# Order of the first loads, of a clearing and of the output weights, and sixteen extra transposes on TensorE, in a two-layer attention and expert kernel

## The edit

ScalarE issues the load of w0 only when the first 512 rows have landed. GpSimd clears v0 only when VectorE has scaled the rows of the first turn. TensorE transposes the identity sixteen times, into PSUM that nothing reads, after the identity has landed and ahead of the rows. wo1 is loaded in eight parts of 256 KB, one in each of blocks 2 to 9 and behind that block's load and store in the queue, in place of one load of 2 MB ahead of them at block 2; the first projection of layer 1 waits for all eight parts.

```diff
--- before.py
+++ after.py
@@ -91,6 +91,9 @@
 W0V = W1O
 W0S = W0F
 assert W0V + HPQ * CT * D <= WCOLS and W0F + E0 * EW <= (NH1 - 2) * HW and E1 * EW <= WCOLS
+
+
+WARM = 4
 
 
 def w1_head(h):
@@ -1497,7 +1500,7 @@
 
             def project(pp):
                 if pp == 0:
-                    pe.wait_ge(wo1_loaded, 16)
+                    pe.wait_ge(wo1_loaded, 16 * PAIR1)
                     pe.wait_ge(lg1_copied, TILES)
                 pe.wait_ge(ogT_ready.sem, ogT_ready.at(t, pp + 1))
                 for hh in range(2):
@@ -2260,13 +2263,13 @@
             for b in range(RINGX):
                 load_block(b)
             for b in range(NB0):
-                if b == 2:
-                    sp.wait_ge(y_copied, 1)
-                    sp.dma_start(weights[:, W1O:WCOLS], A["wo1"]).then_inc(wo1_loaded, 16)
                 if b + RINGX < NB0:
                     load_block(b + RINGX)
                 if b >= 2:
                     store_block(b - 2)
+                if 2 <= b < 2 + PAIR1:
+                    a = 2 * (b - 2) * D
+                    sp.dma_start(weights[:, W1O + a:W1O + a + 2 * D], A["wo1"][:, a:a + 2 * D]).then_inc(wo1_loaded, 16)
             store_block(NB0 - 2)
             store_block(NB0 - 1)
             for pp in range(1, PAIR1):
@@ -2332,6 +2335,7 @@
             pool.memset(ones_r[:, :].bitcast(F32), 1.0).then_inc(pow_rows, 1)
             pool.wait_ge(pow_rows, 5)
             norm0.pool_all(pool, 0)
+            pool.wait_ge(norm0.xn_ready.sem, norm0.xn_ready.at(0, CT))
             pool.memset(v0, 0.0).then_inc(pow_rows, 1)
             pool.wait_ge(consts_loaded, NCONST)
             pool.wait_ge(s2_upper, 1)
@@ -2461,6 +2465,7 @@
 
         @block.scalar
         def _(act):
+            act.wait_ge(x_first, 16)
             act.dma_start(weights[:, W0Q:W0F], A["w0"]).then_inc(w0_loaded, 16)
             norm0.act_all(act, 0)
             act.wait_ge(bias_done, 1)
@@ -2486,6 +2491,9 @@
         @block.tensor
         def _(pe):
             pe.wait_ge(first_loaded, 16 * len(first_loads))
+
+            for n in range(4 * WARM):
+                pe.transpose(ps[:, 7, (n % 4) * P:(n % 4 + 1) * P], ident[:, :], ident[:, :])
             norm0.pe_all(pe, 0)
             pe.wait_ge(w0_loaded, 16)
             pe_attention0(pe)
```

## What the kernel has to compute

```python
x = L0_attn_hidden_states                      # 8 x 256 x 256, f32
xn = layernorm(x)
s = attention0(xn)      # 32 heads of 8, causal softmax: q, k, v, output weights w0
g = silu(experts0(xn))  # 8 experts, top 2, plus a shared one
x = x + s * g
xn = layernorm(x)
s = attention1(xn)      # 16 heads of 128, 64 slots each, output weights Wo (wo1)
g = silu(experts1(xn))  # 16 experts, top 4, plus a shared one
x = x + s * g
```

## Where the time went without the edit

| | before |
|---|---|
| time, median of 3 runs | 1906.38 us (1905.06 to 1911.1) |
| profiled execution: time, span | 1910.86 us, 1909.0 us |
| TensorE matmul busy, share of the span | 1774.0 us, 93% |
| VectorE, ScalarE, GpSimd busy | 1268.0, 908.8, 857.1 us |
| mean granted clock of TensorE | 0.974 |
| share of TensorE in the chain that ended last | 78% |
| first transposes of rows on TensorE begin at | 15.59 us |
| w0 load: issue to landing | 6.0 us |
| load of the other 1,536 rows: issue, to landing | 10.15 us, 10.8 us |
| write of wo1 to SBUF issued at | 375.54 us |

### Profiler output for the unedited kernel

One profiled execution on the slowest core, in us unless ns is written; L12 is line 12 of the kernel. 1 busy time (PEld: TensorE's weight loads), 2 busy tenths in 40 slices (PEclk: granted clock), 3 DMA queues, 4 the chain that ended last, 5 costly groups with the idle time before them and its releaser, 6 DMA issues.

```text
span 1909.0 us, 34158 instructions
## 1 busy us (share of the span) xinstructions
PE 1774.0 (93%) x11310; PEld 1403.9 (74%) x11310; DVE 1268.0 (66%) x2787; ACT 908.8 (48%) x2986; POOL 857.1 (45%) x943
## 2 busy tenths in 40 slices
PE   5999989899879999999999999999999998999976
PEld 3666666577657877888878888788888885777644
DVE  4888898634576788877667667667666763444456
ACT  2777777534334444454545544444444443444322
POOL 2011014200565655666767667667676761000255
PEclk8999999999999999999999999999999998999988
DMA  6874543232420000000000000000001233333333
GB/s 218 276 256 142 204 134 114 93 113 89 163 89 7 1 12 2 4 3 14 22 13 18 20 15 20 15 12 23 13 12 45 84 106 117 108 106 106 100 113 110
DMA packets 103684, 148.39 MB, mean 78 GB/s; under 512 B 11776, under 2 KB 84608, under 8 KB 100960
## 3 DMA queue, kind: packets, MB, share of 16 engines
q1 hardware_dynamic: 94160, 119.94, 19.5%
q0 software_dynamic: 9216, 25.18, 3.9%
q10 hardware_dynamic: 144, 1.05, 0.1%
HBM read 81.64 MB, written 64.49 MB: 77 GB/s over the span
## 4 chain that ended last, share of the span: by engine, by line
PE 78%; DVE 10%; issue 5%; POOL 3%; ACT 2%; DMA 2%; another core or an unknown queue 0%; SPq 0%; DVEq 0%; ACTq 0%; POOLq 0%
PE ps L1419 12%; PE ps L1434 9%; PE ps L1506 5%; PE ps L1952 5%; PE ps L1460 5%; PE ps L705 4%; PE ps L1448 3%; PE ps L1447 3%; PE ps L1446 3%; PE ps L959 2%; PE ps L1441 2%; PE ps L1969 2%; PE ps L1971 2%; PE ps L724 2%; PE ps L1980 2%
## 5 line engine op out<-in xcount | busy, mean ns | idle before, releaser
L1419 PE MATMUL ps<-work,weights 128*128 128x256 f32 x1024 | 248.9, 386 | 1.2 <-DVE work L1692 1.1
L1434 PE MATMUL ps<-split 128*128 128x512 f32 x768 | 227.7, 418 | 0.0
L1419 PEld LDWEIGHTS ps<-work,weights 128*128 128x128 f32 x1024 | 186.8, 192 | 23.9 <-DVE work L1692 1.7
L1834 POOL TENSOR_TENSOR work<-work,rope 128x512 f32<-128x512 f32 x128 | 164.7, 1287 | 54.0 <-ACT work L1607 54.0
L2147 POOL DMA_INDIRECT work<-yg,work x64 | 62.8, 982 | 243.8 <-DMA yg<-work 207.6
L1840 POOL TENSOR_TENSOR work<-work 128x512 f32<-128x512 f32 x128 | 164.5, 1285 | 5.0
L1434 PEld LDWEIGHTS ps<-split 128*128 128x128 f32 x768 | 130.7, 190 | 24.8
L827 DVE COPY work<-ps 128x384 f32<-128x384 f32 x256 | 129.7, 547 | 19.8 <-PE ps L705 19.5
L810 ACT ACTIVATE work<-ps,work 128x128 f32<-128x128 f32 x256 | 94.5, 369 | 84.3 <-DVE work L907 73.6
L705 PE MATMUL ps<-ident,work 128*128 128x128 f32 x768 | 115.0, 281 | 17.5 <-DVE work L827 15.6
L1506 PE MATMUL ps<-weights,work 128*128 128x256 f32 x512 | 124.7, 388 | 2.5 <-ACT work L1663 2.5
(11 more groups left out here) (240 smaller groups left out, 4458.6 us busy)
## 6 DMA issues: line engine op xcount, KB each, us to landing
heads_by_part<-split SPq DMA_DIRECT2D x64, 256.0 KB, 3.9
split<-heads_by_part SPq DMA_DIRECT2D x64, 256.0 KB
work<-xg SPq DMA_DIRECT2D x118, 128.0 KB
yg<-work SPq DMA_DIRECT2D x118, 128.0 KB, 1.7
xg<-work SPq DMA_DIRECT2D x13, 1024.0 KB, 5.9
weights<-in_w SPq DMA_DIRECT2D x8, 1024.0 KB, 6.2
weights<-in_f SPq DMA_DIRECT2D x8, 1024.0 KB, 5.1
weights<-in_f SPq DMA_DIRECT2D x8, 608.0 KB, 4.7
```

The source lines that it names most:

```text
L1419: last = pe.matmul(ps[:, 2, which * SEQ:(which + 1) * SEQ], w1(h, (which * KC + kc) * P, P), xT[:, kc, :], start=kc == 0, stop=kc == KC - 1)
L1434: last = pe.matmul(ps[:, 3, :], x1_split[:, xp, kc, c * P:(c + 1) * P], w_vg[:, n % 2, wp, kc, :], start=i == 0, stop=i == KC * len(TERMS) ...
L1834: pool.tensor_tensor(qk[:, h % 4, :, :], raw[:, h % 2, :, :], rope[:, 0, :].unsqueeze(1).broadcast_to([P, 2, SEQ]), ALU.mult).then_inc(rot ...
```

## Expected

The prediction saw TensorE standing still in two places, the chain at the start and the blocks behind wo1's load. 1.5 + 3.2 + 2 + 6.1 = 12.8 us, less about 1 us, gave 1894.5 us, between 1889 and 1900.

## Timing with the edit

About level: a run takes 0.4% less time than it did.

| | before | after |
|---|---|---|
| time, median of 22 runs each | 1908.84 us (1902.67 to 1916.92) | 1900.01 us (1894.21 to 1909.78) |
| ratio, 95% interval | | 0.996 (0.9947 to 0.9972) |
| profiled execution: time, span | 1910.86, 1909.0 us | 1900.07, 1898.2 us |
| mean granted clock of TensorE | 0.974 | 0.977 |
| rows landed / rows' first transposes | 7.55 / 15.59 us | 4.74 / 9.51 us |

The kernel became 0.40% faster, which is 5.3 to 10.1 us by the interval. By the two medians it is 8.8 us. 11.8 us were forecast, and the measured time stands 0.01 us above the forecast range.

What follows compares the result with a forecast made beforehand.

Steps and rivals of the forecast that it cites:

- Rows landing earlier with the load of w0 behind them: At the start VectorE waits 7.55 us for rows sharing the DMA engines with w0; w0 behind them gives 1.5 us less.
- The scaling of the rows without GpSimd's clearing beside it: At the start one scaling instruction takes 3.59 us while GpSimd clears; moving the clearing gives back 3.2 us.
- Sixteen transposes that bring TensorE to full speed before the rows: At the start they make the first projections fast; up to 2.7 us to be had, 2 us counted on the chain.
- Scratch writes that meet the load of the other rows: At the start the scratch writes, now earlier, meet that load; about 1 us may go again.
- The wait for a gathered block behind the 2 MB load of the output weights: In the blocks TensorE waits 4.19 us, then runs slowly; 6.1 us are lost, eight small parts give back nearly all.

Runs made afterwards that it cites:

- the run with the long stretch of matmuls: The changed kernel with 48 matmuls of the tile of ones, 128 columns each, in place of the sixteen transposes; 1881.00 us, ratio 0.9842.

## Looking back

### Why the prediction was right in its direction and too large in its size

The main cause of the measured outcome, 0.40% less time, is that TensorE's wait at the start became shorter and one wait between blocks went away. The new order of w0's load and of the clearing brought the first scores from 36.34 to 30.96 us; alone it gave a ratio of 0.9971 (0.9952 to 0.9991). The eight parts of the output weights took away the wait for a gathered block; alone they gave 0.9957 (0.9939 to 0.9974), and in the traces 6.13 us between two blocks. Neither interval of the two parts reaches 1. The transposes of the identity have no part in it that these runs show: without them the ratio to the kernel before was 0.9936 (0.9915 to 0.9957), with them 0.996 (0.9947 to 0.9972), each against the kernel before in its own series.

Point by point, 12.8 us less 1 us were forecast, 1894.5 us in a range of 1889 to 1900; measured were 1900.01 us, by the medians 8.8 us less than before.

- Rows landing earlier with the load of w0 behind them, forecast 1.5 us: right in kind, too small. They landed 2.8 us earlier (4.74 for 7.55 us).
- The scaling of the rows without GpSimd's clearing beside it, forecast 3.2 us: right. The longest scaling fell from 3,586 to 415 ns. The Trainium skill, "SBUF — State Buffer", section "SBUF: two separate sides", says of the port pair of VectorE and GpSimd that it "is an exclusive lock, not a bandwidth split"; the trace agrees, since one instruction of about 0.4 us was held for as long as the 3.50 us clearing ran, and not all four somewhat longer.
- Sixteen transposes that bring TensorE to full speed before the rows, forecast 2 us: this step failed, it gave nothing. They kept TensorE busy for 3.68 us, from 5.20 to 8.88 us. Then came idle gaps of 0.64 us, for the scaling, and 0.77 us, for ScalarE's copy, and the first four projections still took 3.77 us. The size was fair: with TensorE busy for 12.77 us from 1.16 us on, without a gap before the rows, the rows' transposes took 1.04 us for 1.97 and the first four projections 1.97 us for 3.77, 2.7 us in all. What was wrong is that these sixteen would raise the clock; whether they were too few or the gaps behind them too long, no run separates. The Trainium skill, "TensorE: Matmul & The Clock Gate", section "What's actually happening", says that the throttled state is the default and activity releases it; the run with the long stretch of matmuls agrees, by these numbers.
- Scratch writes that meet the load of the other rows, forecast 1 us given back: right in kind. 0.7 us were given back between the rows' transposes (6.08 us ahead) and the first scores (5.38 us ahead). The last of the writes took 4.94 us to land where it was issued as that load landed (22.81 and 22.8 us), and 3.95 and 4.00 us in two profiles where it was issued after that landing: 1.0 us after it with TensorE busy from 1.16 us on, and 8.2 us after it in the kernel before. No run moved that load alone.
- The wait for a gathered block behind the 2 MB load of the output weights, forecast 6.1 us: right in the traces of the changed kernel and of the one with the eight parts alone, against that of the kernel before. But of the 6.1 us read there about 2.2 belonged to one execution. In two other profiles with the 2 MB load in its place the wait was 3.65 and 3.67 us, the clock didn't fall behind it, and it cost 3.9 us. The runs fit the larger price better: with the eight parts alone they were 5.0 to 11.7 us faster than the kernel before. How often the clock falls behind this wait stays open.

The clock that fell in the one and not in the other shows in the stretch of 380 to 395 us (columns: stretch, its length, busy time of TensorE, its weight loads, VectorE, ScalarE and GpSimd, granted clock, DMA share, GB/s), first of the kernel before, then of the same with 48 tiny matmuls at its start:

```profile
380.00:395.00 15.00, 10.81 (x45) 7.79 (x44) 4.02 (x11) 3.93 (x11) 0.00 (x0) 0.89 0.47 157
```
```profile
380.00:395.00 15.00, 11.35 (x57) 8.69 (x56) 5.20 (x15) 4.87 (x14) 0.00 (x0) 1.00 0.57 198
```

So in the one pair of traces the sum came out nearly as forecast, by luck: behind the block wait the changed kernel was 11.9 us ahead, because the rows' landing (1.3 us more than forecast) made up for most of the 2 us of the transposes that gave nothing. The failed step of the sum is these transposes. Without them it comes to 9.8 us, inside the 5.3 to 10.1 us that the runs show. Of the 5.5 us between forecast and measured time 3.0 us are the smaller gain and 2.5 us the starting point: the runs of the same kernel before are over 14 us apart in all (1902.67 to 1916.92), so the 1906.38 us of three runs was no firm ground for a sum of 12 us, and with 22 runs the median was 1908.84 us.

A second step was silent: that what a stage gains in one pair of traces reaches the end of every run. In that pair the lead rose to 12.9 us at 975 us and was 10.4 us at 1390 us. It fell in the loop over sequences, where TensorE stands still four times for about 3 us, 11.8 us in all in the changed kernel and 11.0 us before. Two other kernels with the new order of the first loads lost 2.1 and 2.3 us of lead there, the parts of the output weights alone 0.1 us. With 48 tiny matmuls at the start of TensorE's program those waits vanished, in the kernel before and in the changed one, and neither gained on the other there. What in the new start would lengthen the waits no run shows.

Ahead of the blocks the lead moves with the granted clock. Five profiles with the new order stood within 1.2 us of each other at the first scores and were spread over 7.4 us at 309 us, behind code that is the same in all of them. The one furthest back, the changed kernel with the tiny matmuls in place of its transposes, had a granted clock of 0.95 between 60 and 340 us, where the kernel before with the tiny matmuls had 0.97. In their medians these two differ by 7.9 us.

It stays open whether an earlier start loses something ahead of the blocks in general, or whether these few profiles fell so: eight executions with a spread of 7 us don't tell it.

### What to carry to other kernels

Read a wait's cost from more than one profile when a fall of TensorE's clock stands behind it: the wait itself (4.19, 3.67 and 3.65 us) repeats, the slow stretch after it doesn't always. A large load in a queue that also feeds the running loop can be cut into parts, one behind each of the loop's own loads: here eight parts of 256 KB hid fully where one of 2 MB stopped TensorE for 4 us. Work that is meant to bring TensorE to full speed has to be checked at the first matmul that matters, by its duration: a projection of 512 columns took 0.94 us (3.77 us for four) when TensorE was slow and 0.49 us (1.97 us for four) at full speed.

### What the runs showed of the hardware

Instructions put in ahead of a loop in TensorE's program moved the time more than the whole change. 48 tiny matmuls (96 in the trace, 2.74 us in idle time) took away four waits of 11.0 us in all within the loop over sequences, cut the instruction loads there from 55 packets to 19, and made the kernel before 0.9% faster (ratio 0.9909, 0.9885 to 0.9933). The Trainium skill, "Runtime: NRT & Kernel Launch", section "Instruction fetch mechanics", says that a taken branch to instructions that aren't held at the time has to wait for their load. The fewer instruction packets fit with that; where the instructions lay in memory was not looked at, so this account of why is argued and not shown.

While TensorE isn't at full speed at the start, the column of the granted clock doesn't tell it: between 9 and 18 us of the changed kernel it has 1.00, and the first four projections there took 3.77 us, against 1.97 us where a long stretch of matmuls stood ahead of them. The row of that stretch (its length, busy time of TensorE, its weight loads, VectorE, ScalarE and GpSimd, granted clock, DMA share, GB/s):

```profile
9.00:18.00 9.00, 7.72 (x16) 4.05 (x17) 1.91 (x6) 1.86 (x3) 3.73 (x1) 1.00 0.64 211
```
